# Two conditioned transformer blocks: fp32 tails on 32-row groups, V and gate rows ahead of the attention loop, one chain for the last token tile, ScalarE copies of the queries with maxima

## The chip, the cores and the metric

One Trainium2 chip, 8 cores, one program on all of them with different data. Time is device microseconds of the slowest core. Each core has its own engines: TensorE (PE), VectorE (DVE), ScalarE (ACT), GpSimd (POOL) and SyncE (SP), which here only issues DMAs.

## The reference

Two blocks over x of shape (2, 512, 144), each with adaptive layer norm. All in fp32.

```python
mod = silu(c) @ ada_w + ada_b                     # six vectors of 144
h = layer_norm(x) * (1 + scale) + shift
q, k, v = heads(h @ wqkv)                         # 16 heads of 9
x = x + g_msa * (softmax(q k^T / 3) v @ wo + wo_b)
h = layer_norm(x) * (1 + scale2) + shift2
# block 0: feed-forward of 576, gelu
x = x + g_mlp * (gelu(h @ fc1 + b1) @ fc2 + b2)
# block 1: four experts of 576, the two with the largest logits, softmax over them
x = x + g_mlp * sum_e cw[e] * (gelu(h @ w1[e] + b1[e]) @ w2[e] + b2[e])
```

## The kernel before

Each core works on one of the two sequences and owns one of its four tiles of 128 tokens. In layer 0 it computes all four tiles, since layer 1's keys and values need them; in layer 1 it computes queries, attention and experts for its own tile alone.

A width of 144 is 128 + 16. Every product over the width is therefore a *main* matmul over 128 rows and a *tail* over the 16 left and a row of ones for the bias. In `project` the tail is an fp32 matmul with the 17 rows padded to 128. In the feed-forward and the experts it is one bf16 matmul over 6 × 17 = 102 rows, in which the fp32 numbers are split into bf16 parts: POOL splits the weights (`split_weights`, two scalings and two subtractions per piece, two pieces for `fc1` and eight for the experts), VectorE the activations (`modulated_parts` and `tail_parts`, five instructions).

Attention works on pairs of heads. A unit is one pair of heads and one query tile: 32 units in layer 0, 8 in layer 1. Queries and keys are split into bf16 parts (`split`) and transposed by TensorE. At step i of the loop TensorE does `for_max(i)` (L963: all scores, for the maximum only), part of `group_outputs` (L1038: probabilities times V, four column tiles), and `less_max(i - 4)` (L981: scores less the maximum, which enters as two extra rows of the queries). VectorE takes `row_max(i)` (L652), ScalarE the exponential (L446). For each two units, a group g, POOL writes the negative maxima beside the queries (`max_parts`, L283 and L285), TensorE transposes these queries (`less_queries`, L1019), and they are copied from PSUM to `qmT` by `less_out` (L657, VectorE). `less_max(2g)` waits for that copy by `qm_ev`.

Each engine's order is written out by hand. Between the steps of layer 0 lie: on TensorE the keys of heads 4 to 15, the four V products (`values`), four rows of gates (`gate_row`), the later queries, the transposes back to tokens (`outputs_to_tokens`, `tokens_to_heads`) and the projections of finished token tiles; on POOL the key and query splits, gate products (`gate`) and the pieces of `split_weights`, with one `max_parts` behind each. The modulation of a norm from the condition is `columns` (four products of 128 x 145) and `modulation`.

TensorE's clock has two levels; `keep_warm` issues matmuls of no use between the others.

The last token tile of a layer is finished in two parts (`last_outputs`): heads 0 to 11, then 12 to 15, each divided, transposed and copied. The experts' 18 column tiles (`up_tile`) are run mains first, eight ahead of their tails.

## Time and profile before

| | us |
|---|---|
| median of 3 runs | 160.9 (160.64 to 161.92) |
| profiled execution | 161.49 |
| its span, slowest core | 159.9 |
| spans of the eight cores | 154.7 to 159.9 |
| TensorE busy | 135.6 (85%) |
| VectorE busy | 100.2 (63%) |
| ScalarE busy | 78.3 (49%) |
| POOL busy | 67.9 (42%) |

The span runs from the first to the last instruction of a core, and all times of the trace are counted from its start. "Busy" for TensorE is pipelined work with modelled ends. The chain that ended last is split by engine into TensorE 48%, VectorE 15%, issue 11%, POOL 10%, ScalarE 6% and DMA 6%. Most packets are small; nearly all DMA lies in the first 44 us.

### The profile page before, as it was taken

How to read it: one execution, taken by the hardware profiler on the slowest of the kernel's cores; microseconds unless marked ns; L12 is line 12 of the kernel's file. 1: busy time of each engine (PE TensorE's matmuls, PEld its weight loads, DVE VectorE, ACT ScalarE, POOL GpSimd, SP SyncE). 2: the span in 40 equal slices, each digit the busy share in tenths (PEclk: the TensorE clock that was granted, in tenths of full speed). 3: DMA queues.
4: the chain of work that ended last, by engine and by line, in shares of the span. 5: the costliest groups of instructions: out<-in, count | busy, mean ns of one | idle time of the engine just before them, and what ended most of it. 6: DMA issues, size and time to landing. Idle time of an engine off the chain costs nothing.

```text
span 159.9 us, 4585 instructions; the slowest of 8 cores (154.7 to 159.9 us)
## 1 busy us (share of the span) xinstructions
PE 135.6 (85%) x1562; PEld 84.8 (53%) x1562; DVE 100.2 (63%) x255; ACT 78.3 (49%) x114; POOL 67.9 (42%) x153
## 2 busy tenths in 40 slices
PE   5977968978999999798899789989773699578993
PEld 2324634754556565454566557674640256335982
DVE  0038686667766987897894628855869960145551
ACT  3041443359677685955678621182490556801420
POOL 7313146575586777777647104011001139801200
PEclk9999995599999999999999999999999557999999
DMA  4797659938500000000000000000000000000000
GB/s 43 116 246 246 147 112 233 168 115 187 227 0 4 4 0 4 6 2 4 0 4 4 0 0 0 4 4 0 0 0 4 0 0 4 0 0 2 4 0 18
DMA packets 5836, 7.65 MB, mean 48 GB/s; under 512 B 311, under 2 KB 4698, under 8 KB 5585
## 3 DMA queue, kind: packets, MB, share of 16 engines
q1 hardware_dynamic: 5671, 7.30, 18.5%
q10 hardware_dynamic: 144, 0.07, 1.1%
q8 instruction: 13, 0.21, 0.6%
q14 instruction: 8, 0.07, 0.1%
HBM read 7.29 MB, written 0.07 MB: 46 GB/s over the span
## 4 chain that ended last, share of the span: by engine, by line
PE 48%; DVE 15%; issue 11%; POOL 10%; ACT 6%; DMA 6%; DVEq 1%; POOLq 0%; ACTq 0%
PE ps L1038 9%; DMA X<-in_x 6%; PE ps L981 5%; DVE mx L652 5%; PE ps L963 5%; PE ps L1288 3%; PE ps L1258 3%; POOL wR L266 2%; ACT kT L393 2%; ACT prob L446 2%; PE ps L1174 2%; POOL wR L268 2%; POOL w_rest L268 2%; PE ps L828 2%; PE ps L870 2%
## 5 line engine op out<-in xcount | busy, mean ns | idle before, releaser
L652 DVE TENSOR_REDUCE mx<-ps 128x2 f32<-128x1024 f32 x40 | 48.4, 1221 | 10.9 <-PE ps L963 10.2
L446 ACT ACTIVATE prob<-ps 128x1024 f32<-128x1024 f32 x40 | 40.3, 1024 | 16.4 <-PE ps L981 15.4
L1038 PE MATMUL ps<-prob,vS 128*32 128x128 f32 x640 | 26.7, 289 | 0.0
L828 PE MATMUL ps<-warm 128*128 128x512 bf16 x69 | 19.9, 428 | 1.6 <-DVE warm L674 1.6
L963 PE MATMUL ps<-kT,qT 54*128 54x512 bf16 x80 | 17.2, 421 | 4.3 <-ACT prob L446 1.7
L1038 PEld LDWEIGHTS ps<-prob,vS 128*32 128x32 f32 x640 | 15.8, 113 | 8.1 <-issue 6.7
L981 PE MATMUL ps<-qmT,kT 56*128 56x128 bf16 x320 | 17.8, 231 | 1.8 <-DVE qmT L657 1.8
L259 POOL TENSOR_TENSOR rstd<-ve,minus_half 128x2 f32<-128x2 f32 (+1 forms) x7 | 4.9, 697 | 32.8 <-DVE ve L572 32.8
L283 POOL CAST qk<-mx 128x4 bf16<-128x4 f32 x20 | 4.0, 201 | 28.2 <-DVE mx L652 26.9
L981 PEld LDWEIGHTS ps<-qmT,kT 56*128 56x128 bf16 x320 | 10.3, 99 | 10.5 <-issue 10.0
L828 PEld LDWEIGHTS ps<-warm 128*128 128x128 bf16 x69 | 7.2, 108 | 9.5 <-issue 5.4
L266 POOL TENSOR_SCALAR wR<-w_rest,cst 102x288 bf16<-102x288 f32 (+1 forms) x20 | 10.2, 511 | 2.2 <-POOL w_rest L268 2.0
L399 ACT ACTIVATE hT<-ps,ab_b,ab_a 128x256 f32<-128x256 f32 (+1 forms) x7 | 3.8, 549 | 12.9 <-PE ps L836 10.3
L393 ACT ACTIVATE kT<-ps 128x1024 bf16<-128x1024 bf16 x7 | 6.9, 1039 | 6.1 <-PE ps L922 6.1
L657 DVE COPY qmT<-ps 128x256 bf16<-128x256 bf16 x20 | 5.7, 284 | 6.5 <-PE ps L1019 6.5
L563 DVE BATCH_NORM_STATS2 st<-X 128x6 f32<-128x144 f32 x13 | 3.7, 304 | 9.5 <-DMA X<-in_x 8.8
L963 PEld LDWEIGHTS ps<-kT,qT 54*128 54x128 bf16 x80 | 4.5, 97 | 8.3 <-issue 7.4
L298 POOL TENSOR_TENSOR w<-w,gates 128x288 f32<-128x288 f32 (+1 forms) x12 | 8.8, 776 | 0.0
L1019 PE MATMUL ps<-idb,qk 128*128 128x128 bf16 x40 | 5.9, 231 | 2.5 <-POOL qk L285 2.5
L268 POOL TENSOR_TENSOR wR<-w_rest,wR 102x288 bf16<-102x288 f32 (+1 forms) x10 | 7.4, 735 | 1.5
L268 POOL TENSOR_TENSOR w_rest<-w_rest,wR 102x288 f32<-102x288 f32 (+1 forms) x10 | 7.3, 733 | 1.5
L393 ACT ACTIVATE qT<-ps 128x512 bf16<-128x512 bf16 (+1 forms) x7 | 5.4, 777 | 4.8 <-PE ps L883 2.1
(149 smaller groups left out, 224.6 us busy)
## 6 DMA issues: line engine op xcount, KB each, us to landing
w<-in_w SPq DMA_DIRECT2D x1, 1296.0 KB, 17.3
w_m<-in_w SPq DMA_DIRECT2D x1, 1152.0 KB, 9.1
w_rest<-in_w_parts SPq DMA_DIRECT2D x1, 919.6 KB
ada_c<-in_ada_cols SPq DMA_DIRECT2D x2, 290.0 KB, 8.8
...
```

Of the source, the lines that this page charges most:

```text
L266: pool.tensor_scalar(part, rest, less[0:RP, 2 + n:3 + n], 1.0, ALU.mult, ALU.mult).then_inc(s["w_split"], 1)
L268: pool.tensor_tensor(part if n else rest, rest, part, ALU.subtract).then_inc(s["w_split"], 1)
L298: pool.tensor_tensor(to, to, by, ALU.mult).then_inc(s["gated"], 1)
L393: act.activation(out_, in_, ACT.Copy).then_inc(sem_, 1)
L446: act.activation(prob[:, g % PROBS, 2 * pp:2 * pp + 2, :, :], ps[:, b:b + 2, :].rearrange("p b (c q) -> p b c q", c=T), ACT.Exp, scale=1.0 ...
L652: v.reduce_max(mx[:, j % 2, 2 * n:2 * n + 2], ps[:, b:b + 2, :], AX.X, negate=True).then_inc(q["mx"], 1)
L657: v.tensor_copy(qmT[:, g % 2, :, :].rearrange("p n s -> p (n s)"), psb[other_bank(l, 2 * g + 3)][:, 0:2 * P]).then_inc(q["qm_ev"], 1)
L828: mm(ps[:, bank, :], warm[:, 0:P], warm[:, :], start=True, stop=True)
L963: last = mm(ps[:, b + hh, :], qT[rows, j % 2, n, :], kT[rows, n, :], start=True, stop=True)
L981: last = mm(ps[:, b + hh, c * P:(c + 1) * P], kT[rows, k % NPAIR, c * P:(c + 1) * P], qmT[rows, g % 2, pp, :], start=True, stop=True)
L1019: last = pe.transpose(psb[other_bank(l, 2 * g + 3)][:, pp * P:(pp + 1) * P], qk[:, 0, j, 4 * m + 2 * pp:4 * m + 2 * pp + 2, :], idb[:, :])
L1038: last = mm(ps[RG * h:RG * (h + 1), bank, c0:c0 + P], vS[:, m, c, h, :], prob[:, g % PROBS, h, c, :], start=(c == 0), stop=(c == T - 1), t ...
```

## The change

- The bf16 parts and their splits go, on POOL and on VectorE. Feed-forward and expert tails are fp32 matmuls over 32 rows (17 filled up with zeros). The tail of the normalised tokens is written on several 32-row groups by small matmuls in column tiles (`transpose_z`), the weights lie in `w1_t` on the group of their output's bank (`tail_at`), and consecutive tails use different groups and banks. `project` puts the tails of two token tiles on two groups. `w_tail` is now 64 rows for both layers in one DMA.
- V is computed ahead of layer 0's loop, gate row 0 too; gate rows 1 to 3 come in steps 1, 3 and 8. `columns` 1 to 3 move to steps 8, 10 and 12.
- `less_out` moves to ScalarE in layer 0 and for group 0 of layer 1. In layer 0 it stands behind each odd exponential.
- POOL gates the expert weights within layer 0's loop.
- Layer 1: queries and keys are evacuated in another order, VectorE copies one half of the keys, POOL splits a quarter of them, and warm-up matmuls stand ahead of each `for_max`.
- The last token tile goes through one chain: all 16 heads divided, transposed and copied at once, and the transposes stand ahead of the feed-forward matmuls.
- Experts: three sets of six tiles, mains, then tails; gelu works on three banks at once.

```diff
             for k in range(NU[0]):
                 exponential(0, k)
-                if k == 0:
-                    act.wait_ge(s["gate_mm"], 1)
-                    values_out(0, 3)
-                    gate_out(0)
+                if k % 2 and k // 2 + 1 < NGRP[0]:
+                    less_out(0, k // 2 + 1)
                 if k == 1:
                     queries_out(0, 1, 0, NPAIR, 7, 2)
...
             for i in range(NU[0]):
                 row_max(0, i)
-                if i % 2 and i >= 3:
-                    less_out(0, (i - 3) // 2)
+                if i in (8, 10, 12):
+                    columns(i // 2 - 3)
+                    modulation(i // 2 - 3)
...
-            for m in range(FC1_PIECES):
-                split_fc1(m)
-                max_parts(0, 6 + m)
-            pool.wait_ge(s["wt2_in"], 16)
-            for m in range(5):
-                split_experts(m)
-                max_parts(0, 8 + m)
+            for n in range(5):
+                gate(w2_1[:, 2 * n:2 * n + 2, :], gates[:, 3:4, :].broadcast_to([P, 2, D]))
+                max_parts(0, 8 + n)
...
             queries(0, 0, 0, NPAIR, 7)
-            keep_warm(4, 4)
+            values(0)
+            values(1)
             keys(0)
-            keep_warm(4, 2)
+            gate_row(0)
...
                 for t in tiles_of(n, u):
                     k0 = 0 if l == 0 or t == 0 else D
-                    mm(ps[:, QKV_BANK[l][t], k0:c1], hR[:, u, (t % TU) * P:(t % TU + 1) * P],
-                       w_tail[:, W_QKV[l] + k0:W_QKV[l] + c1], start=False, stop=True).then_inc(s["qkv_mm"], 1)
+                    rows = slice(RG * (t % TU), RG * (t % TU + 1))
+                    mm(ps[:, QKV_BANK[l][t], k0:c1], hR[rows, u, 0:P], w_tail[rows, l, k0:c1],
+                       start=False, stop=True).then_inc(s["qkv_mm"], 1)
...
-            keep_warm(1, 4)
             pe.wait_ge(a[1]["spv"], NSPLIT_Q + 2 * NSPLIT_K)
-            pe.wait_ge(a[1]["q_ev"], 1)
             keys_half(1, 0)
+            pe.wait_ge(a[1]["spp"], NSPLIT_K)
             pe.wait_ge(s["v_ev"], T + 1)
             keys_half(1, 1)
             for i in range(NU[1] + LAG):
                 if i < NU[1]:
-                    for_max(1, i, 0)
+                    for_max(1, i, 2 if i <= LAG else 1)
...
             group_outputs(1, NGRP[1] - 2, 1)
-            outputs_to_tokens(1, 0)
             group_outputs(1, NGRP[1] - 1, 0)
             group_outputs(1, NGRP[1] - 1, 1)
+            outputs_to_tokens(1, 0)
+            keep_warm(3, 1)
             last_to_tokens(1)
-            last_tokens_first_heads(1)
-            keep_warm(3, 1)
-            last_tokens_last_heads(1)
-            pe.wait_ge(s["last_ev"], 3)
+            keep_warm(3, 4)
+            last_tokens_to_heads(1)
+            keep_warm(3, 3)
+            pe.wait_ge(s["last_ev"], 2)
             project_first_heads(1, 0)
-            keep_warm(3, 1)
-            pe.wait_ge(s["last_ev"], 4)
             project_last_heads(1, 0)
...
-                for m in range(lo, min(lo + 4, NM1)):
-                    up_tile(m, False)
-                for m in range(lo + UP_AHEAD, min(lo + UP_AHEAD + 4, NM1)):
+                for m in range(UP_GROUPS[g], UP_GROUPS[g + 1]):
                     up_tile(m, True)
+                if g == 0:
+                    pe.wait_ge(ln[3]["r"], 1)
+                    rows = slice(RG * LOGIT_GROUP, RG * (LOGIT_GROUP + 1))
+                    mm(ps[:, LOGIT_BANK, 0:E], hR[rows, 0, 0:P], w1_t[rows, NWT1:NWT1 + E], start=False, stop=True).then_inc(s["lg_mm"], 1)
+                for m in range(2):
+                    for b in range(3):
+                        up_tile(UP_GROUPS[g] + 2 * b + m, False)
```

## Rows read from the trace of the kernel before

**Rows 1.** Cores: span and mean granted TensorE clock of two of the eight.
```profile
core 0: 155.9 us, clock 0.967
...
core 7: 159.9 us, clock 0.947
```

**Rows 2.** Stretches, core 7: length, busy time per engine (instructions), TensorE clock, DMA share, GB/s.
```profile
25.00:33.00 8.00, 7.79 (x51) 5.19 (x51) 5.28 (x6) 2.94 (x5) 4.59 (x15) 0.61 0.88 179
...
126.00:134.00 8.00, 7.68 (x100) 4.14 (x98) 4.16 (x5) 4.94 (x6) 3.84 (x9) 0.52 0.00 0
```

**Rows 3.** Timeline of core 0, TensorE and ScalarE: start us, length us, instructions.
```profile
17.60 0.61 PE L903 MATMUL ps<-idb,qk 128*128 128x128 bf16 x8
...
29.91 1.02 ACT L446 ACTIVATE prob<-ps 128x1024 f32<-128x1024 f32 x1
```

**Rows 4.** Timeline of core 7, ScalarE.
```profile
33.94 1.02 ACT L446 ACTIVATE prob<-ps 128x1024 f32<-128x1024 f32 x1
...
49.82 2.15 ACT L446 ACTIVATE prob<-ps 128x1024 f32<-128x1024 f32 x2
...
87.14 1.02 ACT L446 ACTIVATE prob<-ps 128x1024 f32<-128x1024 f32 x1 [0.47 <-PE ps L981]
88.06 0.56 ACT L399 ACTIVATE hT<-ps,ab_b,ab_a 128x256 f32<-128x256 f32 x1
...
125.82 2.05 ACT L446 ACTIVATE prob<-ps 128x1024 f32<-128x1024 f32 x2 [5.50 <-PE ps L981]
...
135.26 2.00 ACT L446 ACTIVATE prob<-ps 128x1024 f32<-128x1024 f32 x2 [0.24 <-PE ps L981]
```

**Rows 5.** Timeline of core 7, TensorE; an fp32 matmul counts as two.
```profile
19.87 0.61 PE L903 MATMUL ps<-idb,qk 128*128 128x128 bf16 x8
...
49.32 0.40 PE L981 MATMUL ps<-qmT,kT 56*128 56x128 bf16 x8
49.55 0.38 PE L963 MATMUL ps<-kT,qT 54*128 54x512 bf16 x2
...
50.44 0.40 PE L981 MATMUL ps<-qmT,kT 56*128 56x128 bf16 x8
...
51.88 0.40 PE L981 MATMUL ps<-qmT,kT 56*128 56x128 bf16 x8
...
54.63 0.66 PE L1051 MATMUL ps<-cst,oS 128*128 128x128 f32 x4
...
79.73 0.40 PE L981 MATMUL ps<-qmT,kT 56*128 56x128 bf16 x8 [0.53 <-DVE qmT L657]
...
146.61 2.03 PE L1258 MATMUL ps<-hT,w_m 128*128 128x128 f32 x16
...
151.95 5.43 PE L1288 MATMUL ps<-w,hm 128*128 128x144 f32 x40
```

**Rows 6.** Chain that ended last, 57 to 76 us: start us, us, what.
```profile
58.71 0.21 POOL qk L283
...
62.39 0.21 POOL qk L283
```

**Rows 7.** Groups by line: names, shapes, count | busy, mean ns | idle before.
```profile
L652 DVE TENSOR_REDUCE mx<-ps 128x2 f32<-128x1024 f32 x40 | 48.4, 1221 | 10.9 <-PE ps L963 10.2 <-issue 0.3
```

**Rows 8.** Copies of line 393 by tile: ns min/median/max, first and last start.
```profile
L393 ACT ACTIVATE qT<-ps x7: 597/597/1025, 20.8 to 115.3; 128x512 bf16<-128x512 bf16 x4, 128x1024 bf16<-128x1024 bf16 x3
...
L393 ACT ACTIVATE oT<-ps x3: 377/384/384, 59.0 to 85.3; 108x256 f32<-108x256 f32 x3
```

**Rows 9.** Timeline of core 7, VectorE.
```profile
79.19 0.28 DVE L657 COPY qmT<-ps 128x256 bf16<-128x256 bf16 x1
...
96.35 0.31 DVE L672 TENSOR_TENSOR X<-ps,X 128x144 f32<-128x144 f32 x1 [1.37 <-PE ps L1081]
...
142.83 0.31 DVE L672 TENSOR_TENSOR X<-ps,X 128x144 f32<-128x144 f32 x1 [0.82 <-PE ps L1081]
```

**Rows 10.** Chain that ended last, whole span, in order of time.
```profile
88.05 0.44 PE ps L1081 x2
```

More of the change, by code:

```diff
@@ L148, in two_blocks @@
         gates = sb("gates", [P, 4, D])
-        NC_ = (P, 8, 8, E, 4)
+        NC_ = (P, 8, 8, E)
         cst = sb("cst", [P, sum(NC_)])
-        idf, ln_w, ln_b, gate_m, less = [cst[:, sum(NC_[:n]):sum(NC_[:n + 1])] for n in range(5)]
+        idf, ln_w, ln_b, gate_m = [cst[:, sum(NC_[:n]):sum(NC_[:n + 1])] for n in range(4)]
         ln_w = ln_w.rearrange("p (n k) -> p n k", n=4)
@@ L375, in _ @@
                 gate(b2_row[:, 2 * m:2 * m + 2, :], gates[:, 3:4, :].broadcast_to([P, 2, D]))
-            for m in range(0, NM1, 2):
-                gate(w2_1[:, m:m + 2, :], gates[:, 3:4, :].broadcast_to([P, 2, D]))
+            max_parts(0, 7)
+            for n in range(5):
+                gate(w2_1[:, 2 * n:2 * n + 2, :], gates[:, 3:4, :].broadcast_to([P, 2, D]))
+                max_parts(0, 8 + n)
+            gate(w2_1[:, 10:12, :], gates[:, 3:4, :].broadcast_to([P, 2, D]))
+            max_parts(0, 13)
+            rstd_of(1, 0)
+            max_parts(0, 14)
+            max_parts(0, 15)
+            for n in range(6, 9):
+                gate(w2_1[:, 2 * n:2 * n + 2, :], gates[:, 3:4, :].broadcast_to([P, 2, D]))
+            gate_proj(1)
+            rstd_of(1, 1)
+            for u in range(U):
+                rstd_of(2, u)
+            pool.wait_ge(s["qk_ev"], 2 * T)
+            split(pool, a[1]["spp"], 0, 1, slice(TU, T), slice(NH // 2, NH), sp_p)
+            for n in range(NHG):
+                max_parts(1, n)
             rstd_of(3, 0)
@@ L430, in keys_half_out, with less_out @@
                      psb[KEYS1_BANK[h][m]].rearrange("p (n s) -> p n s", s=SU), a[1]["k_ev"])
+            def less_out(l, g):
+                q = a[l]
+                act.wait_ge(q["qm_tr"], g + 1)
+                copy(qmT[:, g % 2, :, :].rearrange("p n s -> p (n s)"), psb[other_bank(l, 2 * g + 3)][:, 0:2 * P], q["qm_ev"])
             def gate_out(n):
                 act.wait_ge(s["gate_mm"], n + 1)
-                bank, c = (V0_BANK, D) if n == 0 else (7, SU)
-                copy(gates[:, n, :], ps[:, bank, c:c + D], s["gates_a"])
+                copy(gates[:, n, :], ps[:, GATE_BANK[n], GATE_COL[n]:GATE_COL[n] + D], s["gates_a"])
             def exponential(l, k):
@@ L537, in _ @@
                 qk_out(1, t)
-            queries_out(1, 0, 0, NPAIR, 7, 1)
+            queries_out(1, 0, 0, 4, 7, 2)
+            keys_half_out(0, 0)
+            queries_out(1, 0, 4, 8, 7, 2, SU)
             for t in tiles_of(2, 1):
                 values_out(1, t)
-            for m in range(2):
-                keys_half_out(0, m)
-            for m in range(2):
-                keys_half_out(1, m)
+            keys_half_out(0, 1)
+            keys_half_out(1, 1)
+            less_out(1, 0)
             for k in range(NU[1]):
@@ L716, in _ @@
             normalise(1, 0)
[L717 to L721 removed]
+            outputs(0, 2, 3, pv_bank(0, 2 * NHG))
+            tails(1, 0)
             residual(2, "proj_mm", 3, PROJ_BANK[0][2])
@@ L743, in _ @@
             variance_eps(1, 1)
-            columns(2)
             normalise(1, 1)
-            normalise_parts(1, 1)
-            modulation(2)
-            modulated_parts(1, 1)
-            tail_parts(1, 1)
+            tails(1, 1)
             for t in tiles_of(2, 0):
@@ L1164, in up_tail_features @@
                 pe.wait_ge(ln[1]["r"], u + 1)
-                for m in range(NM0):
+                for m in (0, 2, 4, 1, 3):
                     up_part(u, m, False)
@@ L1221, in _ @@
             pe.wait_ge(s["x_new"], 2 * T)
-            queries(1, 0, 0, NPAIR, 7)
+            for h in range(2):
+                queries(1, 0, 4 * h, 4 * h + 4, 7, SU * h)
             pe.wait_ge(a[1]["spv"], NSPLIT_Q + NSPLIT_K)
@@ L1299, in _lay_out, with tail @@
     L0, L1 = "L0_cond_", "L1_cond_"
-    def tail(w, under, times=NPART):
-        return np.concatenate([w[P:D], under] * times)
+    def tail(w, under, times=1):
+        return np.concatenate([filled(np.concatenate([w[P:D], under]), RG)] * times)
     def filled(w, rows=P):
@@ L1314, in _lay_out @@
             parts = [w[:, m * D:(m + 1) * D].T for m in (lo, lo + 1)]
-            ada_cols += [c[0:P] for c in parts] + [filled(tail(c, np.zeros((1, D + 1), np.float32))) for c in parts]
+            ada_cols += [c[0:P] for c in parts] + [tail(c, np.zeros((1, D + 1), np.float32), 4) for c in parts]
     ada_gates = np.concatenate([w[:, m * D:(m + 1) * D] for w in ada_wb for m in (2, 5)], axis=1)
```

365 lines of the change are left out of this document (146 added, 219 removed).

## The prediction

> **What bounds the kernel now.** I read the cores first [rows 1]. Cores 0 and 7 differ by 4.0 us in span and also in mean clock, so the metric is set by what makes core 7 slow. Its stretches [rows 2] show TensorE at a mean of 0.61 of full clock at 25 to 33 us and 0.52 at 126 to 134 us: nearly all of it at the lower level. Core 0 starts its first query transposes at 17.60 us and its first exponential at 29.91 us [rows 3]; core 7 does so at 19.87 and 33.94 [rows 4, 5]. So 2.27 us of core 7's lag is there when the transposes start (its input landed later), and 4.03 − 2.27 = 1.8 us is the price of the low clock at 25 to 33 us.
>
> Then the chain that ended last. I number the steps of layer 0 by their exponentials, E(0) to E(31). Two consecutive groups' max parts stand 3.68 us apart in that chain, 58.71 and 62.39 [rows 6], and between them it never leaves POOL, which splits a piece of the expert weights there: the loop can't do a pair of steps faster. TensorE, left to its own pace, does a pair in 2.56 us (score matmuls L981 at 49.32, 50.44 and 51.88 [rows 5]). VectorE has two row maxima of 1.22 [rows 7], which overlap by 0.1, and one copy, also about 2.6. So POOL is the slowest of three near neighbours. E(8) is at 49.82 and E(31) at 87.14 [rows 4]: 37.3 us for 11 pairs and the last step, extras included.
>
> **Edit 1, `less_out` goes from VectorE to ScalarE (layer 0).** Here I expect the loop's gain to be lost. In ScalarE's program `less_out(g)` stands behind E(2g−1); `less_max(2g)` on TensorE waits for it, and E(2g) for that. This is a ring. Its length: an exponential to the next ScalarE instruction 0.92 (87.14 to 88.06 [rows 4]); the copy, which no row shows on ScalarE in this shape: the nearest is one of as many elements, 108x256 out of PSUM, at 0.38 [rows 8], above it the 512-element copy at 0.60 [rows 8], below it VectorE's own 0.28 [rows 9]; I take 0.38. Copy's end to the scores 0.26 (79.19 + 0.28 = 79.47 to 79.73 [rows 5, 9]). Scores to their exponential 0.50 (49.32 to 49.82 [rows 4, 5]). E(2g) to E(2g+1) TensorE's step, 1.13 (49.32 to 50.44 [rows 5]; two exponentials in 2.15 at 49.82 [rows 4]). Sum 0.92 + 0.38 + 0.26 + 0.50 + 1.13 = 3.19 us a pair; with 0.28 it is 3.09, with 0.60 3.41. TensorE idles 0.6 of it.
>
> The Trainium skill, ScalarE: Activation LUTs, Rules for kernel authors, sends cheap elementwise work to VectorE and budgets about 0.3 us plus 0.83 ns an element for an ACTIVATE. By that the copy is an estimated 0.51 us and a pair 3.32, 1.4 us more over 11 pairs; the row of 0.38 decides for me.
>
> Work that TensorE does between `less_out` and the scores, because it waits for the same copy (`qm_ev`), adds to the ring instead of hiding. From E(8) on: three sets of token transposes, 0.66 long and about 0.57 on the path [rows 5], 1.7; three pairs of head transposes, each half of such a set, 0.8; two projections, each twice 0.44 [rows 10], 1.7; the queries of token tile 3 with ScalarE's copies of them (0.60 [rows 8] twice, less what ScalarE idles anyway) 0.8. Sum 5.0. E(30) to E(31) stood at about 1.5 with the layer norm's transposes between, and gets three small matmuls per tile: 1.65. New E(8) to E(31): 11 × 3.19 + 5.0 + 1.65 = 41.7 us against 37.3. **+4.4**; with the ends of the copy's price +3.3 to +6.8.
>
> **Edit 2, POOL's splits leave.** A pair costs POOL the max parts and one gate product, under 1.5 us by my count; it bounds nothing. That is inside the sum: 3.19 replaces its 3.68. The gate products of the expert weights lie in that slack. Of the DMAs, the bf16 parts go and smaller fp32 tails come, needed far later; only `w_tail` is larger ahead of the first projection (four times the bytes), 0 to 0.5 us; I take 0, as a warm-up stands before that projection.
>
> **Edit 3, V and gates out of the steps, 32-row tails, up to E(8).** The tails of two token tiles sit on rows 0 to 31 and 32 to 63. For bf16 row groups overlap: eight 128-column score matmuls on two groups take 0.23 (49.32 to 49.55 [rows 5]), where one after another at a column per cycle of 2.4 GHz they need 0.43. fp32 on row groups is in no row; bounds are no overlap and full overlap, and I take half the time, about 0.5 off each of two projections, of which 0.65 reaches the key splits. `values` runs where TensorE warmed itself, 2 us instead of 1, under VectorE's splits. TensorE stays dense, so I expect no low clock here. Walked through: first maximum 23.25, third keys copied from 27.1, `less_out(0)` behind `keys_out(3)` at 31.0, E(0) at 32.15 instead of 33.94 [rows 4], −1.8. The ring takes some back: E(2) and E(4) wait for transposes, a gate row and the copies ahead of them, and E(8) comes at 48.4 for 49.82 [rows 4]. **−1.4.** `columns` in steps 8, 10, 12 costs VectorE some 1.5 us each in pairs of nearly 4 us where maxima fill 2.3: hidden by TensorE's queries and gate row, up to +1 if not.
>
> **Edit 4, from E(31) to layer 1's keys.** The five-instruction tail chain becomes one; it was hidden by TensorE's feed-forward matmuls. What shortens the path is the last tile's one chain. Before, the residual of tile 3 starts at 96.35 [rows 9], 9.2 after E(31). Now, after E(31): 1.3 to the last values, 1.0 for them, 0.8 for copy and transpose, three mains under the divide to 4.6, head transposes 0.3, two mains 0.9, five fp32 tails on three row groups 0.9, projection 0.9, 0.1 to VectorE: 7.7. **−1.55.** Behind it the first gelu waits for four tails, +0.3, the extra tail transposes cost +0.2, and the residual no longer stands behind the tail chain and tails overlap in `project`, −0.4. **−1.45** in all; without overlap +2.
>
> **Edit 5, layer 1's loop.** Half of the second key split goes to POOL, one key copy to VectorE, `columns(3)` is gone; two warm-up matmuls stand ahead of each early maximum. The first maximum starts 0.5 sooner, the first exponential 1.7 sooner than 125.82 [rows 4], as ScalarE copies while VectorE takes maxima. If the clock stays up, later steps take 1.1 to 1.3 us, and the last exponential, the second of the pair at 135.26 [rows 4], so at about 136.2, comes at 133.6. **−2.6**; with the low clock −0.5.
>
> **Edit 6, last tile and experts of layer 1.** From the last exponential to the residual at 142.83 [rows 9] 6.6 us; now 1.3 + 1.0 + 0.8 + 0.9 for divide + 0.5 for head transposes + 0.5 copy + 1.1 projection = 6.1. **−0.5.** From 146.61 to 151.95 [rows 5] TensorE has no gap: 18 mains at 0.24 (eight in 2.03 [rows 5]) are 4.3, the bf16 tails 1.0. As fp32 they cost 18 × 0.24 / 3 = 1.45, some 0.2 for changing tile shapes, and the tail transposes ahead 0.25. **+0.9**; without overlap +3.5. Routing comes earlier but hides behind TensorE.
>
> **Sum:** +4.4 − 1.4 − 1.45 − 2.6 − 0.5 + 0.9 = −0.65 us. The profiled execution ran 161.49 us with a span of 159.9, so 160.8 now; it lies 0.6 above the median of the runs, and against the median of 160.9 I say **160.3**.
>
> **Rivals.** (A) The ring doesn't rule: with POOL's chain gone a pair falls to TensorE's 2.56 plus some waiting, 2.8. For it: POOL held the chain for long. Against it: the order in ScalarE's program. 11 × −0.4: **156**. (B) The clock falls in layer 1 all the same. For it: four warm-ups before the loop are gone, TensorE waits there for POOL's half of the split, and at the low clock the new warm-ups take twice as long; against it: each maximum brings its own. +2.1: **162.4**, slower than before; it decides once the low clock covers most of the loop, as it does now. (C) fp32 matmuls on different row groups run one after another: +2.6 in the experts, +3.4 in the feed-forward halves, +1 in projections: **167**. (D) The low clock of layer 0 stays on the slowest core, so the change doesn't do there what it could: +1.8: **162.1**.
>
> **Chances.** Forecast 0.40, A 0.22, B 0.23, C 0.07, D 0.08. A measurement of this kernel can tell about 1% from no change. The forecast's own range (copy's price, `w_tail`, `columns`) is 158.5 to 162.5 and gives 0.12 to faster, 0.24 to the same, 0.04 to slower. A is all faster, C slower, B and D about half same, half slower. Faster 0.34, same 0.38, slower 0.28. The range of 8 in 10 reaches from A to beyond B: 156.3 to 164.3.
>
> **What would show it.** ScalarE in layer 0: pairs 3.1 to 3.3 us apart where nothing extra lies between, idle before the even exponentials; TensorE idle before L981's line, released by ScalarE's `qmT`; E(8) to E(31) near 41.7. Pairs below 2.9 show A. The clock of layer 1's loop shows B, that of 24 to 32 us D. Six expert tails in about 0.5 us are right, in 1.4 they show C. I am wrong in kind if VectorE or POOL holds the loop's chain, or if E(31) comes earlier than before.

## The result, and the profile after

The changed kernel takes 175.7 us (median; 174.7 to 178.4) against 161.2 of the kernel before on the same chip: ratio 1.087, interval 1.079 to 1.096. It is slower by 14.4 us where the prediction had 0.65 less. The profiled execution took 176.23 us, its slowest core is now core 3. Other kernels below ran on other chips, each beside the kernel before, so what is compared is their distance to it. Where a ratio is missing below (e2, e3, e10), all executions but at most one fell into a slower state of the chip, so the difference of their medians may be some per cent too large.

Cores of the changed kernel, against [rows 1]:

```profile
core 0: 171.2 us, clock 0.950
...
core 3: 174.6 us, clock 0.932
core 4: 166.0 us, clock 0.959
```

I cut both slowest cores at the same four marks, all on ScalarE: the first and the last exponential of layer 0, E(0) and E(31); K, the end of layer 1's last copy of keys and queries out of `project`; and the start of the last exponential of layer 1. For before they are 33.94, 87.14 [rows 4], 115.11 and 136.24; for the changed kernel these rows of core 3's ScalarE timeline give them:

```profile
34.40 1.02 ACT L376 ACTIVATE kT<-ps 128x1024 bf16<-128x1024 bf16 x1 [1.83 <-PE ps L862]
35.32 0.38 ACT L376 ACTIVATE qmT<-ps 128x256 bf16<-128x256 bf16 x1
36.65 1.94 ACT L433 ACTIVATE prob<-ps 128x1024 f32<-128x1024 f32 x2 [0.96 <-PE ps L927]
...
56.08 2.15 ACT L433 ACTIVATE prob<-ps 128x1024 f32<-128x1024 f32 x2 [0.31 <-PE ps L927]
58.12 0.38 ACT L376 ACTIVATE qmT<-ps 128x256 bf16<-128x256 bf16 x1
58.38 0.60 ACT L376 ACTIVATE oS<-ps 128x512 f32<-128x512 f32 x1
59.25 2.15 ACT L433 ACTIVATE prob<-ps 128x1024 f32<-128x1024 f32 x2 [0.26 <-PE ps L927]
...
97.86 1.02 ACT L433 ACTIVATE prob<-ps 128x1024 f32<-128x1024 f32 x1 [0.96 <-PE ps L927]
...
130.32 0.47 ACT L376 ACTIVATE qk<-ps 128x144 f32<-128x144 f32 x2 [2.13 <-PE ps L799]
...
140.41 1.02 ACT L433 ACTIVATE prob<-ps 128x1024 f32<-128x1024 f32 x1 [0.91 <-PE ps L927]
...
148.57 2.00 ACT L433 ACTIVATE prob<-ps 128x1024 f32<-128x1024 f32 x2 [0.24 <-PE ps L927]
```

| stretch, us | before, core 7 | after, core 3 | change | predicted |
|---|---|---|---|---|
| start to E(0) | 33.9 | 36.7 | +2.7 | −1.8 |
| E(0) to E(31) | 53.2 | 61.2 | +8.0 | +4.8 |
| E(31) to K | 28.0 | 32.9 | +5.0 | −1.45 |
| K to last exponential | 21.1 | 18.8 | −2.4 | −2.6 |
| to the end | 23.7 | 25.1 | +1.4 | +0.4 |

(Predicted for the second line: 48.4 − 32.15 + 41.7 = 57.95 less 53.2.) The changes add up to 14.7, the difference of the spans.

The ring is there to the tenth: from 56.08 to 59.25 a pair takes 3.17 us, the copy 0.38, and E(8) to E(31) is 41.8. VectorE's maxima wait for TensorE 13.4 us where they waited 10.2 [rows 7], and TensorE's scores wait for ScalarE's copy. Groups by line of the changed kernel:

```profile
L610 DVE TENSOR_REDUCE mx<-ps 128x2 f32<-128x1024 f32 x40 | 48.3, 1223 | 13.9 <-PE ps L909 13.4
...
L927 PE MATMUL ps<-qmT,kT 56*128 56x128 bf16 x320 | 17.8, 231 | 4.4 <-ACT qmT L376 3.4
...
L376 ACT ACTIVATE qmT<-ps 128x256 bf16<-128x256 bf16 x17 | 6.5, 382 | 3.4 <-PE ps L965 3.4
```

The Trainium skill (ScalarE: Activation LUTs, Rules for kernel authors) would have the copy at an estimated 0.51 us; the row has 0.38 and decides.

What the prediction did not have lies ahead of E(8). Stretches of core 3, columns as in [rows 2]:

```profile
34.00:44.00 10.00, 6.40 (x68) 3.62 (x69) 4.77 (x5) 6.75 (x9) 5.36 (x14) 0.66 0.04 13
44.00:53.00 9.00, 8.30 (x112) 4.62 (x112) 6.84 (x26) 4.24 (x6) 2.59 (x7) 0.62 0.01 2
...
126.00:134.00 8.00, 5.62 (x49) 3.40 (x48) 5.87 (x18) 5.12 (x13) 2.36 (x5) 1.00 0.01 2
```

TensorE is busy 64% of the first stretch and runs much of it at 1.2 GHz. All eight cores show the low clock somewhere between 25 and 58 us, for 6.8 to 20.5 us in all; before only cores 5, 6 and 7 did, within 20 to 35 us. In layer 1 it is the other way round: 1.00 here for 0.52 in [rows 2]. TensorE's timeline of core 3 shows what it waits for in the first steps:

```profile
35.95 0.61 PE L927 MATMUL ps<-qmT,kT 56*128 56x128 bf16 x8 [1.97 <-ACT qmT L376]
...
39.01 1.01 PE L843 MATMUL ps<-idb,qk 128*128 128x128 bf16 x8 [0.58 <-ACT qmT L376]
...
44.02 0.48 PE L822 MATMUL ps<-ada_g,cb_m 128*128 128x144 f32 x2 [1.00 <-ACT qmT L376]
...
49.40 0.58 PE L843 MATMUL ps<-idb,qk 128*128 128x128 bf16 x4 [0.68 <-ACT qmT L376]
```

Always ScalarE's copy, and not only ahead of the scores (L927): the transposes of later token tiles' queries (L843) and a gate row (L822) wait for it too.

### The profile page after: what moved, and what is told of

Its sections match the earlier page's. It is cut to its first block, busy times and chain, and to the rows that moved or that the text cites. A ratio compares the mean times of both kernels' runs of the same rounds, so it can differ in the third digit from the quotient of the medians.

```text
span 174.6 us, 4596 instructions; the slowest of 8 cores (165.7 to 174.6 us)
## 1 busy us (share of the span) xinstructions
PE 146.3 (84%) x1635; PEld 86.6 (50%) x1635; DVE 89.8 (51%) x216; ACT 82.1 (47%) x130; POOL 44.0 (25%) x116
## 4 chain that ended last, share of the span: by engine, by line
PE 58%; issue 14%; ACT 9%; DVE 6%; DMA 6%; POOL 4%; DVEq 0%; SPq 0%; ACTq 0%; POOLq 0%
PE ps L983 9%; PE ps L927 8%; DMA ada_c<-in_ada_cols 6%; ACT prob L433 5%; PE ps L771 4%; PE ps L1110 3%; ACT qmT L376 3%; PE ps L1221 3%; DVE mx L610 3%; PE ps L782 3%; PE ps L793 3%; PE ps L909 3%; PE ps L1090 3%; PE ps L1187 3%; PE ps L1093 2%
## 5 line engine op out<-in xcount | busy, mean ns | idle before, releaser
L610 DVE TENSOR_REDUCE mx<-ps 128x2 f32<-128x1024 f32 x40 | 48.3, 1223 | 13.9 <-PE ps L909 13.4
L433 ACT ACTIVATE prob<-ps 128x1024 f32<-128x1024 f32 x40 | 40.4, 1024 | 15.3 <-PE ps L927 14.5
L771 PE MATMUL ps<-warm 128*128 128x512 bf16 x78 | 22.3, 415 | 1.8 <-DVE warm L631 1.6
L927 PE MATMUL ps<-qmT,kT 56*128 56x128 bf16 x320 | 17.8, 231 | 4.4 <-ACT qmT L376 3.4
L983 PEld LDWEIGHTS ps<-prob,vS 128*32 128x32 f32 x640 | 16.3, 114 | 9.1 <-issue 7.6
L909 PE MATMUL ps<-kT,qT 54*128 54x512 bf16 x80 | 17.3, 418 | 1.3 <-ACT prob L433 1.0
L927 PEld LDWEIGHTS ps<-qmT,kT 56*128 56x128 bf16 x320 | 10.7, 99 | 12.6 <-issue 12.4
L581 DVE TENSOR_SCALAR hR<-ps,ab_a,ab_b 64x128 f32<-64x128 f32 (+2 forms) x7 | 3.1, 442 | 17.2 <-PE ps L782 17.2
L376 ACT ACTIVATE qk<-ps 128x288 f32<-128x288 f32 (+1 forms) x8 | 2.5, 363 | 12.8 <-PE ps L799 12.8
L376 ACT ACTIVATE kT<-ps 128x1024 bf16<-128x1024 bf16 x6 | 6.2, 1029 | 4.3 <-PE ps L862 3.9
L376 ACT ACTIVATE qmT<-ps 128x256 bf16<-128x256 bf16 x17 | 6.5, 382 | 3.4 <-PE ps L965 3.4
L779 PE MATMUL ps<-cst,z 128*128 128x128 f32 x13 | 4.3, 334 | 4.3 <-DVE z L573 4.3
L629 DVE TENSOR_TENSOR X<-ps,X 128x144 f32<-128x144 f32 x9 | 2.6, 303 | 10.0 <-PE ps L1022 7.9
```

What stands on the lines that cost most here:

```text
L376: act.activation(out_, in_, ACT.Copy).then_inc(sem_, 1)
L433: act.activation(prob[:, g % PROBS, 2 * pp:2 * pp + 2, :, :], ps[:, b:b + 2, :].rearrange("p b (c q) -> p b c q", c=T), ACT.Exp, scale=1.0 ...
L610: v.reduce_max(mx[:, j % 2, 2 * n:2 * n + 2], ps[:, b:b + 2, :], AX.X, negate=True).then_inc(q["mx"], 1)
L771: mm(ps[:, bank, :], warm[:, 0:P], warm[:, :], start=True, stop=True)
L909: last = mm(ps[:, b + hh, :], qT[rows, j % 2, n, :], kT[rows, n, :], start=True, stop=True)
L927: last = mm(ps[:, b + hh, c * P:(c + 1) * P], kT[rows, k % NPAIR, c * P:(c + 1) * P], qmT[rows, g % 2, pp, :], start=True, stop=True)
```

## The experiments

The theories. T1: the place of `less_out` in ScalarE's program is the large part of the loss, by the ring and by the waits that lower the clock in the first steps. T2: V and gate rows leaving the steps lower the clock, or `columns` in steps 8, 10 and 12 makes VectorE the bound. T3: fp32 tails on three row groups hardly overlap, which costs E(31) to K and the experts. A summary of all runs first; "over before" is the difference of the medians on the same chip, the stretches are minimum and maximum over the eight cores of the profiled execution. Differences between two rows carry about 1 us of uncertainty: by the ratios instead of the medians, e1 gains 7.5 us on the changed kernel for 8.3, e5 6.3 for 6.8, e4 5.0 for 5.9, and e8 loses 5.7 for 4.7.

| kernel | median us | over before | E(0) to E(31) | E(31) to K | K to last exp. |
|---|---|---|---|---|---|
| before | 161.2 | 0 | 53.0–53.5 | 28.0 | 20.2–21.2 |
| changed | 175.7 | +14.4 | 59.3–63.3 | 30.2–32.9 | 18.8 |
| e1 changed, copy on VectorE | 166.3 | +6.1 | 53.3–55.8 | 30.2–31.8 | 18.6–18.8 |
| e2 before, copy on ScalarE | 176.1 | +15.8 | 64.1–69.8 | 27.6 | 20.3–21.2 |
| e3 changed, warm-ups in steps | 177.3 | +17.0 | 60.6–64.0 | 30.2–31.8 | 18.6–18.8 |
| e4 changed, no tails | 168.7 | +8.5 | 59.4–62.9 | 26.0–27.6 | 18.6–19.0 |
| e5 changed, copy one place earlier | 168.0 | +7.6 | 55.3–56.7 | 30.2–31.8 | 18.6–18.8 |
| e6 before, layer 1's part | 161.5 | +1.0 | 56.2–56.7 | 27.6 | 18.6 |
| e7 before, warm-ups in layer 1 | 161.9 | +1.4 | 53.1–53.2 | 28.0 | 19.9–21.7 |
| e8 changed, tails on one row group | 179.6 | +19.1 | 59.4–64.7 | 31.4–34.7 | 18.6–18.8 |
| e9 as e6, `columns` in feed-forward | 160.2 | −1.0 | 53.1–53.5 | 29.2 | 18.6 |
| e10 as e1, `columns` out of the steps | 164.3 | +3.1 | 49.5–52.9 | 30.2–33.1 | 18.6–19.0 |
| e11 before, a quarter of the splits | 159.6 | −1.6 | 51.8–53.5 | 28.0 | 20.3–21.2 |
| e12 as e10, `w_tail` in two | 164.7 | +3.5 | 49.5–54.0 | 30.2–33.3 | 18.6–19.0 |
| e13 as e6, `columns(3)` late | 159.5 | −2.0 | 53.1–53.5 | 28.0 | 18.6 |
| e14 changed, warm-ups in the wait | 177.5 | +16.0 | 62.7–64.6 | 30.2–33.0 | 18.6–19.0 |

### The ring: e1, e2, e5

e1 gives the copies back to VectorE, as before (ScalarE's lines go, and the last copy stands behind the outputs of tile 2):

```diff
+                if i % 2 and i >= 3:
+                    less_out(0, (i - 3) // 2)       # VectorE, behind row_max(0, i)
```

> The changed kernel, with layer 0's less_out given back to VectorE where it stood before (behind the row maxima of odd steps); all else as changed. Theory 1 (the ring through ScalarE costs the loop 4.5 us and, since TensorE then waits in every pair, is also why the clock is low in the first steps): E(8) to E(31) falls from 41.8 to 34 to 36.5 us (with POOL's splits gone nothing holds a pair above VectorE's 2.7), TensorE's clock in layer 0 from E(0) on is full, E(0) to E(8) falls from 16.5-21 to about 15.5, and the time is 163 to 167 us instead of 175.7. Theory 2 (the low clock of the first steps comes from V and gate rows having left the steps, whoever copies the queries): the loop gains the same 5 to 7 us, but the clock stays low at 35 to 53 us on most cores and E(0) to E(8) stays above 17: 167 to 170 us. Theory 3 (VectorE is now the bound, columns() in steps 8, 10, 12 above all): E(8) to E(31) stays above 39 and the time above 171.

Ratio 1.041 (1.034 to 1.047): 8.3 us of the 14.4 are gone. E(0) to E(31) fell by 6 to 7.5. T1 had two things wrong. E(8) to E(31) is 37.9 to 38.1 where the clock is full, not 34 to 36.5. And the low clock is rarer, not gone: it is still there on seven cores somewhere in 32 to 56 us, with E(0) to E(8) at 15.1 to 17.1. So ScalarE's copy isn't all that brings it.

e2 is the mirror: the kernel before with this one edit.

```diff
             for k in range(NU[0]):
                 exponential(0, k)
+                if k % 2 and k // 2 + 1 < NGRP[0]:
+                    less_out(0, k // 2 + 1)
```

> The kernel before, with one part of the change alone: layer 0's less_out is ScalarE's. POOL still splits the weights, V and gates are still in the steps. Theory 1 (ring): E(8) to E(31) rises from 37.3 to about 41.7-43 us (ring and extras, and POOL's 3.68 a pair in between), and the low clock turns up between 35 and 53 us on most cores: 165 to 168 us against 161. Theory 2 (low clock comes from V and gates leaving the steps): the loop costs 4.5 to 6 us more, but E(0) to E(8) stays near 16 at full clock: 165 to 166 us. If POOL hides the ring because both wait for the same max parts: within 1 us of 161.

15.8 us slower, as much as the whole change, and two to three times what was expected of the ring. E(0) to E(31) takes 64 to 70 us for 53; the three cores with the least low clock ahead of E(8), under 14 us of it, still take 64.1 to 64.5. Behind E(8) the ring has its forecast price here too: E(8) to E(31) is 41.5 to 42.4. The rest is ahead of it: E(0) to E(8) takes 22.6 to 27.4 us for 15.7 to 16.3. ScalarE's timeline of core 0 in the first steps:

```profile
44.45 1.02 ACT L451 ACTIVATE prob<-ps 128x1024 f32<-128x1024 f32 x1 [1.27 <-PE ps L986]
46.43 1.02 ACT L451 ACTIVATE prob<-ps 128x1024 f32<-128x1024 f32 x1 [0.96 <-PE ps L986]
47.35 0.38 ACT L393 ACTIVATE qmT<-ps 128x256 bf16<-128x256 bf16 x1
...
51.47 1.02 ACT L451 ACTIVATE prob<-ps 128x1024 f32<-128x1024 f32 x1 [0.72 <-PE ps L986]
```

Two pairs of exponentials begin 7.02 us apart, and in this kernel more stands between copy and scores: V, gate rows, the later queries' transposes and their copies on ScalarE. The granted clock there is 0.50 from 32 to 60 us. So the clock doesn't need V and gates to leave the steps to fall; with them inside it is low for longer. T2's first half falls as the main cause; whether it has a share in what e1 left is not shown.

e5 leaves the copy on ScalarE and moves it one exponential up:

```diff
-                if k % 2 and k // 2 + 1 < NGRP[0]:
+                if k % 2 == 0 and k // 2 + 1 < NGRP[0]:
                     less_out(0, k // 2 + 1)
```

> The changed kernel with less_out still on ScalarE, but each copy one place earlier in its program: behind the even exponential E(2g) instead of the odd E(2g+1). Same engine, same instructions, only the place differs. If the ring by position is the cause (copy of the next group behind the second exponential of this one, scores behind the copy), the copy now runs 1 us earlier, a pair falls from 3.17 to TensorE's own 2.56 to 2.7, E(8) to E(31) falls from 41.8 to 38-39 us as in the kernel with the copy on VectorE (38.1 at full clock), E(0) to E(8) to 14-16, the low clock becomes rarer, and the time is 165 to 168 us. If instead ScalarE's load (two exponentials and the copy, 2.3 us a pair) or the shared queue of extra copies is the cause, nothing changes by the move: 174 to 177 us. If the copy now delays the odd exponential because its transposes aren't there yet, 170 to 173.

Ratio 1.048 (1.038 to 1.058), 6.8 us better than the changed kernel from one moved line: same engine, same instructions. So the cause is the place in the program, not ScalarE's load. ScalarE's timeline of core 2:

```profile
59.39 1.02 ACT L433 ACTIVATE prob<-ps 128x1024 f32<-128x1024 f32 x1 [0.52 <-PE ps L927]
60.73 0.38 ACT L376 ACTIVATE qmT<-ps 128x256 bf16<-128x256 bf16 x1 [0.31 <-PE ps L965]
61.01 1.02 ACT L433 ACTIVATE prob<-ps 128x1024 f32<-128x1024 f32 x1
```

The copy now waits 0.31 us for its transposes and holds the odd exponential a little; by medians over before this is 1.5 us worse than VectorE. The gain isn't even: E(0) to E(8) falls from 17.3 to 21.2 us to 15.1 to 17.6, while E(8) to E(31) is 38.2 on two cores alone. On the six others a low clock within that stretch leaves it at 40.3 to 41.6.

### The clock: e3, e14

```diff
-                    for_max(0, i, 0)
+                    for_max(0, i, 1 if i <= 12 else 0)      # e3
```

> The changed kernel, with one warm-up matmul (128x512, bf16) ahead of each pair of maxima matmuls in steps 0 to 12 of layer 0; its results are overwritten. A price of the low clock by itself: at full clock a warm-up takes about 0.2 us, and TensorE idles 0.6 us a pair in the ring. If the low clock of steps 0 to 8 comes from these idle times, it is gone, E(0) to E(8) falls from 16.5-21 to about 16.3 on every core and the time falls by 3 to 5 us to 171-173. If the idle stretches are too long for one warm-up, or the low clock begins before step 0, the clock stays low, the warm-ups cost 0.4 us each, and the time is 176 to 180 us. E(8) to E(31) stays 41.7 either way.

e14 puts three of them into the wait itself:

```diff
                 b = 2 * score_slot(l, k)
+                if l == 0 and k % 2 == 0 and k <= 12:
+                    keep_warm(b, 3)
+                    pe.wait_ge(q["qm_ev"], g + 1)
```

> The changed kernel with three warm-up matmuls (128x512, bf16, some 0.65 us at full clock, results overwritten) in steps 0 to 12 of layer 0 inside the wait: ahead of the scores of each even k, behind all their other waits and in front of the one for ScalarE's copy. TensorE then has next to no idle time in the ring. If the idle waits there are what lowers the clock: full clock from E(0) on, E(0) to E(8) 15.9 to 16.5 on all cores instead of 16.5 to 21, and the time falls by 2 to 4 us to 172-174. If the low clock begins before the loop (at the key transposes and splits) or the warm-ups at the low level take 1.3 us and lengthen the ring: E(0) to E(8) 19 to 22 and 176 to 179 us.

Both come out at the slower end of what was expected, +17.0 and +16.0 over before (ratio of e14 1.102, 1.095 to 1.109). The timeline of TensorE in e14, core 4, shows why:

```profile
32.96 0.59 PE L771 MATMUL ps<-warm 128*128 128x512 bf16 x2
34.77 0.40 PE L931 MATMUL ps<-qmT,kT 56*128 56x128 bf16 x8 [1.21 <-ACT qmT L376]
...
37.62 0.91 PE L843 MATMUL ps<-idb,qk 128*128 128x128 bf16 x8 [0.80 <-ACT qmT L376]
38.33 1.49 PE L771 MATMUL ps<-warm 128*128 128x512 bf16 x3
```

The filling doesn't cover the first wait (1.21 us are left), and behind it transposes of later queries (three times) and a gate row (once) wait for the same copy, for 0.8 to 1.0 us. Behind the first of these the clock is at the low level; three warm-ups take 1.49 us there, where four took 1.04 at 10.65 us (core 4 of the changed kernel, below), and they now lengthen the ring. The low clock of these steps is shorter than in the changed kernel on most cores (6.8 us on six of them, 3.4 and 10.2 on the others, for 6.8 to 20.5), and still E(0) to E(8) takes 20.0 to 21.9 us: these steps aren't long by the clock alone. What the low clock costs by itself in the changed kernel was not isolated. An estimate is the spread of E(0) to E(31) over cores, 59.3 with 6.8 us of low clock (core 7) and 63.3 with 20.5 us (core 5): 4 us for 13.7 us more of it.

### Who bounds the loop: e10, e11

```diff
-                if i in (8, 10, 12):
-                    columns(i // 2 - 3)
-                    modulation(i // 2 - 3)
```

(e10: on top of e1; `columns(1)` ahead of the loop, 2 and 3 in the feed-forward.)

> The changed kernel with less_out on VectorE as in the run that gave 166.3 us, and columns(1) to columns(3) out of layer 0's steps as well: the first ahead of the loop as before, the others where VectorE waits in the feed-forward. If the three columns() in steps 8, 10 and 12 hold the loop (each 1.5 us of VectorE, TensorE waiting, and the clock falling after it): E(8) to E(31) falls from 38.1 (41-42.6 where the clock was low) to 35 to 36.5 us, E(0) to E(8) stays 13-15 or pays 1 for columns(1), and the time is 163 to 164.5. If VectorE had the time free in these steps: no change, 166 to 167.

164.3 us, executions from 160.8 to 165.5; E(8) to E(31) is 36.5 and E(0) to E(31) 49.5 on seven cores. T2's second half holds with a smaller size: `columns` in the steps cost 1.6 us in E(8) to E(31) at full clock and 2.2 to 4.2 more ahead of E(8) (15.1 to 17.1 in e1, 12.9 here on seven cores). The upper end holds the low clock, which this execution has ahead of E(8) on one core only; e12 below, with the same steps, has it on five, so taking `columns` out doesn't do away with it. It also shows what the rest of edits 2 and 3 is worth, 3.7 us of loop against before.

```diff
-                split_weights(EXP_BOUNDS[m], EXP_BOUNDS[m + 1], 4 * (FC1_PIECES + m))
+                pool.tensor_scalar(wR[:, lo:hi], w_rest[:, lo:hi], less[0:RP, 2:3], 1.0, ALU.mult, ALU.mult).then_inc(s["w_split"], 4)
```

> The kernel before with POOL's split of the expert weights cut to one of its four operations a piece (the bf16 high parts alone; the rest of the weights' tail rows is missing, so the output is off in the last digits): 0.5 us instead of 2.6 between two groups' max parts. If POOL bounds the loop as the prediction reads it (3.68 us a pair, TensorE's own 2.56): E(8) to E(31) falls from 37.3 to 33.5 to 35 us and the time to 157 to 158.5. If TensorE's extras and VectorE (2.7 a pair) are as long as POOL in the mean, POOL's chain being only the one that happens to end last: 36.5 to 37.3, and the time stays within 0.7 us of before. That is rival A's gain measured in the kernel before.

(The output is another than stated there, and not only in its last digits; only the times count.) Ratio 0.993 (0.988 to 0.998), −1.6 us; E(8) to E(31) is 36.05 for 37.3. The stretch from E(8) to E(31) on core 2, first the kernel before, then e11; after the length stand TensorE, its weight loads, VectorE, ScalarE and POOL:

```profile
44.90:82.30 37.40, 34.29 (x658) 20.75 (x660) 30.31 (x49) 26.54 (x32) 26.75 (x57) 1.00 0.01 3
```

```profile
45.80:81.90 36.10, 34.17 (x658) 20.70 (x660) 29.93 (x49) 26.52 (x32) 12.17 (x35) 1.00 0.01 3
```

POOL loses 14.6 us of work, the stretch 1.3. TensorE is busy for 92% of it before and 95% after: it was next, and close behind.

### The tails: e4, e8

e4 leaves out the 32-row tails of the feed-forward's and the experts' first products; e8 puts all on one group.

```diff
 def tail_at(l, m):
-    return RG * (m // 2 if l == 0 else m % 6 // 2)
+    return 0        # e8
```

> The changed kernel without the 32-row fp32 tail matmuls of the feed-forward's first products and of the experts' (two times five of 256 columns, eighteen of 128); their transposes, the logit tail and everything else stay. The bias and 16 of 144 features are missing from these products, so the output is another. Price of the tails if theory 'little overlap' holds: 1.84 us per feed-forward half and 0.65 us per six expert tails, so E(31) to the last keys-and-queries copy of layer 1 falls from 30.2 to 26.5-27 us on cores with a full clock, the last 25 us get 2.0 shorter, and the time falls by 5 to 6 us. If part of it is hidden (gelu or the residual waits instead), less: 3 to 4 us. If tails overlapped nearly fully and the loss of 2.2 us in that stretch is from the extra transposes, the time falls by under 3 us.

> The changed kernel with all 32-row fp32 tails of the feed-forward's and the experts' first products on rows 0 to 31 (the weights lie there too; same number, same shapes, same results). Nothing can overlap by row group now. If three row groups gave overlap before (six tails of 128 columns in 0.65 us where six whole ones take 1.4), six now take 1.4 us, five of 256 columns 2.4 instead of 1.84, and the time rises by 2.2 + 1.2 = 3 to 3.5 us to 178-180. If a tail is short because it has only 32 rows, and not by overlap, nothing changes: 175 to 176.5.

(In e8 weights of several tails share columns and overwrite each other, so the result isn't the same as stated there.) e4: ratio 1.056 (1.047 to 1.066), 5.9 us less over before than the changed kernel, within what was expected; E(31) to K fell from 30.2 to 26.0. e8: ratio 1.123 (1.112 to 1.133), 4.7 more where 3 to 3.5 was expected. TensorE's timeline, the changed kernel (core 7, then the experts on core 3), then e8 (core 0); an fp32 matmul counts as two:

```profile
100.94 1.90 PE L1093 MATMUL ps<-hR,w_t 32*128 32x256 f32 x10
...
108.92 2.54 PE L1090 MATMUL ps<-hT,w_m 128*128 128x256 f32 x10
...
163.78 0.72 PE L1190 MATMUL ps<-hR,w_t 32*128 32x128 f32 x12
164.43 1.60 PE L1187 MATMUL ps<-hT,w_m 128*128 128x128 f32 x12
```

```profile
98.76 2.75 PE L1093 MATMUL ps<-hR,w_t 32*128 32x256 f32 x10
...
159.90 1.60 PE L1190 MATMUL ps<-hR,w_t 32*128 32x128 f32 x12
```

So a tail of 32 rows is no shorter for having few rows: on one group five take 2.75 us where five mains of 128 rows take 2.54, and six take 1.60 where six mains do. Row groups do overlap, but by less than threefold: 2.75/1.90 = 1.45 times at 256 columns, 1.60/0.72 = 2.2 times at 128. The Trainium skill (TensorE: Matmul & The Clock Gate, Measured speedup vs the span model) has 3.07 times for four matmuls of 32 rows and 512 columns; no run here has that shape. The bf16 tails of before took 0.82 us for five (next fence). T3 holds in its cost, 1.08 us for each set of five; "hardly overlap" fits the 256 columns only.

The rest of E(31) to K at full clock is in the small matmuls that write the tail on its row groups. TensorE's timeline of core 7, the kernel before, then the changed one:

```profile
94.54 0.82 PE L1156 MATMUL ps<-hR_parts,wR 102*128 102x256 bf16 x5
...
106.31 0.30 PE L836 MATMUL ps<-cst,z 128*128 128x128 f32 x1 [0.32 <-DVE z L587]
...
106.82 1.15 PE L1174 MATMUL ps<-w,hm 128*128 128x144 f32 x8
...
109.26 1.37 PE L858 MATMUL ps<-w_tail,hR 128*128 128x432 f32 x4
```

```profile
107.07 0.42 PE L782 MATMUL ps<-cst,z 128*32 128x128 f32 x6
107.42 0.33 PE L779 MATMUL ps<-cst,z 128*128 128x128 f32 x1
...
115.43 0.27 PE L779 MATMUL ps<-cst,z 128*128 128x128 f32 x1
115.63 0.41 PE L782 MATMUL ps<-cst,z 128*32 128x128 f32 x2
115.97 0.33 PE L779 MATMUL ps<-cst,z 128*128 128x128 f32 x1
116.23 0.41 PE L782 MATMUL ps<-cst,z 128*32 128x128 f32 x2
116.56 1.25 PE L1110 MATMUL ps<-w,hm 128*128 128x144 f32 x8
...
119.20 0.99 PE L799 MATMUL ps<-w_tail,hR 32*128 32x432 f32 x4
```

Two tiles took 106.31 to 106.82 = 0.51 and now take 115.43 to 116.56 = 1.13, some 0.3 us more a tile. How many groups are written isn't it: three small matmuls take 107.07 to 107.42 = 0.35, one takes 115.63 to 115.97 = 0.34. Two things changed at once, and no run separates them: the small ones were transposes, counted once, and are now fp32 matmuls, counted as two; and they are tiles of 32 columns between full ones. Only `project`'s tails won, 0.38 for two tiles. The residual of tile 3 stands 103.83 − 95.24 = 8.59 us behind E(31) on core 7, for 9.2 before.

### The start: e12

On six of eight cores, not on 3 and 7, TensorE waited 0.3 to 1.4 us for `w_tail` ahead of the first projection. Core 4 of the changed kernel:

```profile
10.65 1.04 PE L771 MATMUL ps<-warm 128*128 128x512 bf16 x4
12.10 1.21 PE L793 MATMUL ps<-wq_m,hT 128*128 128x288 f32 x4 [0.41 <-DMA w_tail<-in_w_tails]
```

```diff
-            sp.dma_start(w_tail[:, :, :], w_tails.rearrange("p (l f) -> p l f", l=2)).then_inc(s["wt_in"], 16)
+            sp.dma_start(w_tail[:, 0, :], w_tails[:, 0:3 * D]).then_inc(s["wt_in"], 16)
...
+            sp.dma_start(w_tail[:, 1, :], w_tails[:, 3 * D:]).then_inc(s["wt1_in"], 16)
```

> As e10_dve_columns, with w_tail's transfer in two: layer 0's half where the whole was, layer 1's half behind the gate weights, as in the kernel before. On cores whose input lands early TensorE waited 0.4 us for the whole w_tail ahead of the first projection. If the transfer's size delays the start: that wait is gone and the first queries come 0.4 us sooner on early cores, the other transfers land up to 0.3 sooner, and the time is 0.2 to 0.5 below e10's. If the slowest core is always one whose input lands late, and the wait doesn't exist there: within 0.2 us of e10.

The wait is gone: from the first modulated tokens to the first copy out of `project` it is 2.69 us on six cores, where e10 has 3.3 to 4.3 on six. The time doesn't show it (164.7 for 164.3; ratio to before 1.021, 1.013 to 1.029): E(0) to E(31) took 49.5 us on three cores and 52.9 to 54.0 on five, where e10 had one such core. That is a miss of the expectation in the time, and a hit in the trace.

### Layer 1's part alone: e6, e7, e9, e13

e6 takes over the order of copies, POOL's share of the key split and the warm-ups of layer 1, and puts `columns(2)` and `columns(3)` into layer 0's steps 10 and 12; e7 takes the warm-ups alone; e9 and e13 only move `columns(3)`.

```diff
-                    for_max(1, i, 0)
+                    for_max(1, i, 2 if i <= LAG else 1)     # e6, e7, e9, e13
...
             less_out(1, NGRP[1] - 1)
+            columns(3)                                      # e13
+            modulation(3)
```

> The kernel before with the change's treatment of layer 1's attention alone: half of the second key split on POOL, one key copy on VectorE, the first less_out on ScalarE, the queries in two halves, warm-ups ahead of each maximum, and columns(2), columns(3) in layer 0's steps 10 and 12. If the changed kernel's gain there (last keys-and-queries copy to last exponential 18.75 us against 20.2 to 21.2) is its own and not lent by other parts: -2.0 to -2.5 us, less 0 to 1.5 for two columns() in the POOL-bound loop: 157.5 to 160 us against about 160.3, faster than both kernels. If POOL's split of the expert weights or its gate products stand ahead of the key split, the first exponential is not earlier: within 1 us of before.

> The kernel before with the warm-up matmuls of layer 1's loop alone (two ahead of each of the first five maxima, one ahead of the last three). Tells what part of layer 1's gain is the clock. If the clock is all that counts, it stays full in 119-134 us, first to last exponential falls from 9.5-10.5 to 9.1 us, -0.3 to -1.3 us on the slowest core; the 1.1 us ahead of the first exponential stays as before: 159 to 160 us. If the clock falls before the loop already, the warm-ups run at the low level and the time rises by 1 to 2 us: 161 to 162.

> As the kernel before with the change's treatment of layer 1's attention, but columns(2) back where it was and columns(3) behind the tail parts of layer 0's second half, where VectorE waits for the feed-forward; layer 0's loop is the one of before again. In the run with both in steps 10 and 12 the stretch from E(0) to E(31) took 56.2 us for 53.2, with a low clock at 40 to 60 us, which ate the gain of 2.0 in layer 1. If that is the whole story: E(0) to E(31) 53.2 again, layer 1's stretch from the last keys-and-queries copy to the last exponential 18.6, and the time 158 to 159.3 us, faster than both kernels by 1 to 2 us. If the copies on ScalarE or POOL's split cost elsewhere: 160 to 161.

> The kernel before with the change's treatment of layer 1's attention; columns(2) where it was, columns(3) behind the last less_out of layer 1, where VectorE waits some 3 us for the last values. The two earlier places cost 3 us in layer 0's loop (steps 10 and 12) and 1.2 us from E(31) to the last keys-and-queries copy (behind the tail parts). If the place is all: E(31) to that copy 28.0 as before, from there to the last exponential 18.6 for 20.2-21.2, and the time is 158.5 to 159.5 against 160.2 to 161.2 of before, ratio 0.988 to 0.992. If columns(3) now delays the last tile's outputs, that stretch grows by up to 1.5 and the ratio is 0.995 to 1.00.

K to last exponential is 18.6 us in e6, e9 and e13 on every core: the gain of 1.6 to 2.6 is the part's own. But e6 gives it back in layer 0 (56.2 for 53.2, with E(0) to E(8) at 17.8 to 19.3 for 15.9 and a low clock within 46 to 54 us on all cores; ratio 1.005, 1.000 to 1.010) and e9 between E(31) and K (29.2 for 28.0; 0.996, 0.992 to 1.000). Only e13, with `columns(3)` where VectorE has nothing to do but wait for the last values, keeps it: 159.5 us, **ratio 0.990 (0.984 to 0.996), faster than both kernels**, if by 1% only. e7 shows that warm-ups alone don't do it: 1.007 (1.001 to 1.013), with four cores at 19.9 us and four at 21.7.

## Why the prediction was wrong

The forecast missed the span by 15.3 us. By the table of stretches 4.5 of them lie ahead of E(0), 3.2 in the loop, 6.4 from E(31) to K, 0.2 in layer 1's loop and 1.0 behind it.

- **"E(8) to E(31) 41.7."** Right: 41.7 to 42.1 on the seven cores where the clock is full there, by its mechanism (pair 3.17 for 3.19, copy 0.382 for 0.38). e1 and e5 show that undoing it gives 3.5 to 4.2 us there at full clock.
- **"TensorE stays dense, so I expect no low clock here."** This step failed. I gave the ring its full price behind E(8) and 0.4 us ahead of it (16.25 for 15.9). There the same copy holds the transposes of later queries, a gate row and the first scores, TensorE was busy 64% of 34 to 44 us, and the clock fell on all cores. E(0) to E(8) took 17.3 to 21.2 us, and E(0) to E(31) came at 59.3 to 63.3 for 57.95. That the copy's place made most of it is shown by e1, e2 and e5; that the waits are what lowers the clock is argued, not shown: e3 and e14 did not keep the clock up, and e1, e10 and e12 have some low clock without the ring.
- **"First maximum 23.25."** It came at 26.9 on core 7 and 27.6 on core 3; 24.4 before. From there on the walk holds: the last key copy 6.8 us later, E(0) 1.33 behind the start of `less_out(0)` (35.32 to 36.65) for 1.15. Three terms ahead of it failed. "`w_tail` … I take 0" was 0.3 to 1.4 us on six cores, and nothing on 3 and 7, the cores compared here. "About 0.5 off each of two projections" was 0.38 at most, and against it stand 0.6 to 0.8 for each of two sets of z transposes, which I had at nothing. And "no low clock here": on cores 3, 5 and 7 the clock was low for 3.4 us within 14 to 18.4 us, and the first projection's mains took 2.15 us there (core 3) for 1.21 on core 4. TensorE idles ahead of the first transposes, 3.9 us on core 3 and 1.9 on core 7; but core 7 of the kernel before idled 1.85 there at full clock, so why it fell stays open. On core 3, 0.7 us is no fault of the forecast: its first transposes start at 13.66 us, those of core 7 before at 12.95. Over the eight cores E(0) is at 34.2 in the mean for 31.0.
- **"Five fp32 tails on three row groups 0.9."** They take 1.84, pitch to pitch; that step explains why the residual of tile 3 gained 0.6 and not 1.55. The same term again in the second half, and **"the extra tail transposes cost +0.2"** was 0.3 for the feed-forward's set (1.17 for 0.85) and 0.6 for `project`'s: with them E(31) to K is +2.2 at full clock, 3.6 above the forecast. The other 2.8 on core 3 are a low clock at 117 to 124 us, which e1, e5 and e10 show on some cores too and of which I know no cause.
- **Edit 5, −2.6:** right, −2.4, and the clock stayed up as forecast.
- **Edit 6:** last exponential to residual 6.4 for 6.1; from the first expert product to the second 166.62 − 160.08 = 6.54 for 5.34 before, +1.2 for the forecast's 0.65, since six tails took 0.65 to 0.7 and not 0.5; and from the residual to the first expert product +0.4 for 0.25.
- **"POOL is the slowest of three near neighbours."** Right, but POOL's lead is 1.3 us over the whole stretch (e11). Rival A's 156 asked for a pair of 2.8, and in e10, without ring, splits and `columns`, E(8) to E(31) still takes 36.5, a gain of 0.8 for A's 4.4.
- **Rivals.** B fell. D's own sign, the low clock at 24 to 32 us, shows on four cores and not on the slowest; the low clock that cost time came later, in the loop's first steps. C, "run one after another", is wrong as said (e8), but much of its price came: of its +7, the halves of the feed-forward and the experts took 3.6 and 1.0 more than the forecast at full clock. C and D had 7 and 8 in 100, and I treated all rivals as alternatives; parts of two came together with the start, which no rival held, and the range missed.
